# A transformer block on eight cores: the first FFN pass in two halves, with a new call order

## The chip, the cores and the metric

The kernel runs on all 8 cores of one Trainium2 chip. Each core has five engines that run their own instruction streams: TensorE (PE, matrix products), VectorE (DVE), ScalarE (ACT), GpSimd (POOL) and SyncE (SP, which here only issues DMAs). The cores share nothing but the chip: each takes 4 of the 32 sequences. The metric is device time in microseconds (us) of the slowest core, and lower is better. A run of this kernel can be told from another when they differ by about 2%.

## The reference

Input x is 32 x 512 x 256 in float32. Three steps follow one another, each added to x:

```python
x = x + 0.5 * ffn(layernorm(x), W_r, W_k, W_v, mu_r, mu_k)
x = x + attention(layernorm(x), Wq, Wk, Wv, Wo, bo)
x = x + 0.5 * ffn(layernorm(x), W_r, W_k, W_v, mu_r, mu_k)

def ffn(x, ...):                       # x_prev is x shifted by one token, zero first
    xr = mu_r * x + (1 - mu_r) * x_prev
    xk = mu_k * x + (1 - mu_k) * x_prev
    r = sigmoid(xr @ W_r.T)
    return r * (square(relu(xk @ W_k.T)) @ W_v.T)

def attention(x, ...):                 # 16 heads of 16 channels; scores are summed over tokens
    energy = einsum("nahd,nbhd->nab", q, k)          # heads against heads
    out = einsum("nab,nbsd->nasd", softmax(energy / 4), v)
    return out.reshape(n, s, c) @ Wo + bo
```

## The kernel before

Each core has B = 4 batches of S = 512 tokens by C = 256 channels, kept in SBUF (`res[b]`) from the first load to the last store. A batch is T = 4 tiles of 128 tokens; N = 2 is the number of chunks of 128 channels. There are eight FFN passes q (q = 0 to 3 before attention, 4 to 7 behind it) and four attention batches b. A pass is a chain over the engines:

- `stats` and `moments` (DVE, L690 and L701) give mean and variance, `root` (POOL, L877) the power -1/2, `normalize_f` (DVE or ACT, as `NORM_BY` says) the normalized tiles `z_f`.
- `turn_f` (PE, L357) transposes z to channels by tokens in PSUM. `scale` (ACT, L563) multiplies by mu, `mix_prev` (DVE, L737) adds the token before, out of PSUM.
- Products are made in three terms of a rounded type (fp32r): high part by high and low part of the weight, low part by the high weight. `mix_high` (ACT, L576) rounds, `mix_low` (DVE or POOL, L234) subtracts. `k_high` and `k_low` (PE, L363), `r_high` and `r_low`, `v_high` and `v_low` are the products. Weights are split alike: `split_high` on ACT, `split_low` on DVE or POOL.
- Behind k come `relu`, `square_high`, `square` (ACT) and `act_low` (DVE), behind r comes `make_gate` (ACT); `apply_gate` (DVE, L746) multiplies the v product by the gate, `add_ffn` (DVE or POOL, L271) adds it to the stream.

Attention of a batch is `gram` (z times z), `turn_a`, `turn_corner`, `gram_wk`, `scores`, `sum_scores`, `spread_attention`, `mix_v`, `heads_first`/`heads_last`, `o_high`/`o_low` on PE. Between them stand small steps on the other engines: `copy_gram_k` (ACT), `mask_scores` and `least` (DVE), `exponent` (ACT), `softmax` and `make_kron` (DVE), `mixed_v_high` (ACT), `mixed_v_low` (DVE), `turn_heads` (DVE), `heads_high`, `heads_low`. `add_attention` (DVE) adds the result, `add_bias` (POOL) the bias.

The order of the calls is written out by hand for each engine, at the end of its block: PE from L500, ACT from L655, DVE from L836, POOL from L891. Each engine runs its list strictly in order and waits on semaphores in it. A table `PSUM` (L206) says which of three PSUM tensors (`ps_a`, `ps_b`, `ps_c`, four tiles wide) each product writes and which event frees it; the fourth, `ps_d`, is attention's. Tables `NORM_BY`, `MIX_LOW_BY`, `ACT_LOW_BY`, `ADD_BY`, `BIAS_BY`, `HEADS_HIGH_BY` (L34 to L40) say which engine takes a step.

In the first pass all four tiles go through statistics, variance and power together; three are normalized by DVE and one by ACT (`normalize_first`). PE first runs `warm(29)`, 29 products of zeros, then the turns of pass 0, then `warm(8)`, then k. At the end, `PARTS` splits the last pass's output into tiles 0 and 1 together, tile 2 and tile 3; each is stored by SP as soon as it is added.

## Time and profile before

| | |
|---|---|
| time, median of 3 runs | 150.69 us (150.62 to 165.34) |
| the profiled execution | 150.84 us; span of its slowest core 149.3 us |
| spans of the eight cores | 147.5 to 149.3 us |
| busy: PE, DVE, ACT, POOL | 141.6, 120.1, 100.7, 65.7 us |
| first product of pass 0 starts, last product ends | 14.72 us, 145.50 us |

The profile is of core 5, the slowest. Busy times of PE overlap one another, because matmuls are pipelined; the distance between two starts is the better price. The chain of waits gives these distances.

### The profile page before, as it was taken

The page shows a single profiled execution, that of the slowest core. Times are in us where ns is not written, and L with a number is a line of the kernel's source. Part 1 is how long each engine was busy: PE and PEld are TensorE (multiplying, and loading weights), DVE is VectorE, ACT ScalarE, POOL GpSimd, SP SyncE. Part 2 cuts the span into 40 slices and gives each one's busy share as a digit, 9 for nine tenths or more (in the row PEclk, how much of TensorE's full clock was granted, in tenths as well). Part 3 has the DMA queues.
Part 4 walks back from the last instruction along what each step waited for, and adds up shares of the span by engine and source line. Part 5 has one row for each costly group of instructions (what it writes and reads, how often), then busy time and mean ns, then how long its engine had stood idle before and what let it go on. Part 6 is the DMA issues. An engine that isn't in the chain of part 4 may idle for free.

```text
span 149.3 us, 3628 instructions; the slowest of 8 cores (147.5 to 149.3 us)
## 1 busy us (share of the span) xinstructions
PE 141.6 (95%) x1038; PEld 133.1 (89%) x1038; DVE 120.1 (80%) x277; ACT 100.7 (67%) x172; POOL 65.7 (44%) x61
## 2 busy tenths in 40 slices
PE   6995999999999999999999999999999999999990
PEld 6995698899989999979999988999988999889990
DVE  0448999997975969997988989798887799888673
ACT  2137999998986994206993068693597967799520
POOL 1052779556395560973219537900073613700040
PEclk9999999999999999999999999999999999999999
DMA  2489940000000000000000000000000000017015
GB/s 61 110 217 289 306 151 2 0 0 4 0 2 4 0 2 0 2 4 0 4 0 0 0 2 4 0 0 0 4 2 0 0 7 0 0 34 250 2 70 211
DMA packets 5969, 6.52 MB, mean 44 GB/s; under 512 B 576, under 2 KB 5056, under 8 KB 5952
## 3 DMA queue, kind: packets, MB, share of 16 engines
q1 hardware_dynamic: 5392, 5.97, 13.3%
q10 hardware_dynamic: 560, 0.33, 0.8%
q8 instruction: 9, 0.15, 0.4%
q14 instruction: 8, 0.07, 0.1%
HBM read 4.20 MB, written 2.10 MB: 42 GB/s over the span
## 4 chain that ended last, share of the span: by engine, by line
PE 84%; DMA 7%; issue 3%; ACT 1%; DVE 1%; SPq 1%; DVEq 0%; ACTq 0%
PE ps_c L334 12%; PE ps_a L334 11%; PE ps_d L348 8%; PE ps_d L409 7%; PE ps_c L342 7%; PE ps_a L342 6%; PE ps_c L319 5%; PE ps_b L311 4%; DMA w_fr<-in_f_wr 4%; PE ps_b L334 4%; PE ps_b L319 3%; DMA res<-in_x 3%; PE ps_a L475 3%; PE ps_b L342 3%; PE ps_c L325 2%
## 5 line engine op out<-in xcount | busy, mean ns | idle before, releaser
L276 POOL TENSOR_TENSOR res<-res,gate 128x512 f32<-128x512 f32 x5 | 7.1, 1419 | 21.0 <-DVE gate L752 21.0
L699 DVE BATCH_NORM_STATS2 stats<-res 128x6 f32<-128x256 f32 x32 | 11.6, 413 | 5.8 <-DMA res<-in_x 5.6
L883 POOL TENSOR_SCALAR neg_mean<-mean_var 128x4 f32<-128x4 f32 x8 | 1.8, 228 | 27.4 <-DVE mean_var L705 27.4
L498 PE MATMUL ps_d<-blank 128*128 128x128 f32 x74 | 11.0, 321 | 1.4 <-POOL blank L891 1.4
L498 PEld LDWEIGHTS ps_d<-blank 128*128 128x128 f32 x74 | 10.8, 236 | 1.4 <-issue 1.4
L238 POOL TENSOR_TENSOR mix0r_l<-mix0r,mix0r_h 128x1024 fp32r<-128x1024 f32 x4 | 10.0, 2510 | 3.6 <-ACT mix0r_h L582 3.6
L537 ACT ACTIVATE z_f<-res,shift,rstd 128x256 f32<-128x256 f32 x20 | 10.7, 598 | 0.8 <-POOL shift L889 0.8
L409 PE MATMUL ps_d<-z_a 128*128 128x256 f32 (+1 forms) x64 | 11.3, 329 | 0.0
L409 PEld LDWEIGHTS ps_d<-z_a 128*128 128x128 f32 x64 | 10.0, 191 | 1.2 <-issue 0.3
L268 POOL TENSOR_TENSOR res<-res,bo_all 128x1024 f32<-128x1024 f32 x4 | 9.5, 2386 | 2.9 <-ACT z_a L537 2.9
L245 DVE TENSOR_TENSOR act_l<-act_k,act_h 128x1024 fp32r<-128x1024 f32 x8 | 9.7, 1216 | 1.1 <-ACT act_k L600 1.1
L238 POOL TENSOR_TENSOR mix1r_l<-mix1r,mix1r_h 128x1024 fp32r<-128x1024 f32 x3 | 8.0, 2653 | 4.7 <-ACT mix1r_h L582 4.7
L276 DVE TENSOR_TENSOR res<-res,gate 128x512 f32<-128x512 f32 (+1 forms) x12 | 9.5, 824 | 0.2
L597 ACT ACTIVATE act_h<-act_k 128x1024 fp32r<-128x1024 f32 x8 | 8.5, 1062 | 0.1
L600 ACT ACTIVATE act_k<-act_k 128x1024 f32<-128x1024 f32 x8 | 8.5, 1066 | 0.0
L642 ACT ACTIVATE prob<-ps_d,low 128x16 f32<-128x16 f32 x4 | 1.1, 274 | 11.0 <-DVE low L790 11.0
L885 POOL TENSOR_TENSOR rstd<-var,minus_half 128x4 f32<-128x4 f32 x8 | 8.3, 1037 | 0.2
L334 PE MATMUL ps_c<-w_fv_h,act_h 128*128 128x256 f32 x32 | 8.2, 288 | 0.0
L334 PE MATMUL ps_c<-w_fv_l,act_h 128*128 128x256 f32 x32 | 8.0, 283 | 0.0
L609 ACT ACTIVATE gate<-ps_a 128x1024 f32<-128x1024 f32 x5 | 5.1, 1022 | 3.5 <-PE ps_a L342 3.5
L238 POOL TENSOR_TENSOR mix1k_l<-mix1k,mix1k_h 128x1024 fp32r<-128x1024 f32 x3 | 7.2, 2401 | 0.0
L311 PE MATMUL ps_b<-constants,z_f 128*128 128x128 f32 x48 | 6.8, 275 | 0.1
(221 smaller groups left out, 507.9 us busy)
## 6 DMA issues: line engine op xcount, KB each, us to landing
res<-in_x SPq DMA_DIRECT2D x7, 256.0 KB, 7.9
out<-res SPq DMA_DIRECT2D x7, 256.0 KB, 2.7
...
```

What stands on the lines that cost most here:

```text
L238: eng.tensor_tensor(mix_l[s][j][:, :, :], mix[s][j][:, :, :], mix_h[s][j][:, :, :].bitcast(F32), ALU.subtract).then_inc(mixed_l[j][MIX_LOW ...
L245: eng.tensor_tensor(act_l[s][:, :, :], act_k[s][:, :, :], act_h[s][:, :, :].bitcast(F32), ALU.subtract).then_inc(act_l_made[ACT_LOW_BY[q]] ...
L276: eng.tensor_tensor(stream, stream, gate[q % 2][:, part, :], ALU.add).then_inc(added[ADD_BY[2 * q + h]].sem, 1)
L311: done = pe.transpose(ps[:, c * S + t * P:c * S + (t + 1) * P], z[:, t, c * P:(c + 1) * P], ident)
L319: pe.matmul(chan(ps)[:, d, :], wp[:, c, d * P:(d + 1) * P], src_h[:, c, :], start=(c == 0 and k == 0), stop=False, skip_group_check=True)
L334: pe.matmul(tok(ps)[:, t, :], src_h[:, c, t * P:(t + 1) * P], wp[:, c, :], start=(t % 2 == 0 and c == 0 and k == 0), stop=False, skip_grou ...
L342: done = pe.matmul(tok(ps)[:, t, :], src_l[:, c, t * P:(t + 1) * P], w_h[:, c, :], start=False, stop=(c == N - 1), skip_group_check=True)
L348: done = pe.matmul(out, lhs, rhs, start=(start and i == 0), stop=(stop and i == len(terms) - 1), skip_group_check=True)
L409: done = pe.matmul(out, za[:, columns.start:columns.start + P], za[:, columns], start=(t == 0 and columns.start == 0), stop=(t == T - 1), ...
L498: pe.matmul(ps_d[:, 0:P], blank[:, :], blank[:, :], start=True, stop=True)
L537: act.activation(z[:, t, :], res[b][:, t, :], ACT.Identity, scale=rstd[n, b][:, t:t + 1], bias=shift[n, b][:, t:t + 1]).then_inc(made.sem, 1)
L699: dve.bn_stats(stats_of[n, b][:, t, :], res[b][:, t, :]).then_inc(stat[n].sem, 1)
```

## The change

The first pass is handled in two halves of two tiles each: statistics, moments, variance, power, normalization, turn, scale and mix_prev of k, rounding and the k product (`first_stats`, `moments_first`, `root_first`, `normalize_first`, `turn_first`, `scale_first`, `mix_prev_first`, `mix_high_first`, `k_first`). The second half is turned into `ps_d`. All its tiles are normalized by DVE. The low part of k and everything of r and v stay whole. Beside this:

- Nine of 32 roundings are made on DVE by a new `mix_high` there, straight from PSUM.
- POOL's `mix_low`, `act_low` and `add_bias` work in two halves, and the tables give POOL all but two of the `mix_low`, two `act_low`, both adds of pass 2 and six others, and two `add_bias` instead of four.
- The last pass has one product, one gate, one add and one store for each tile, odd tiles in `ps_d`; its gate is made in two halves.
- `warm` writes to the bank of k and runs 16, 3 and 6 times instead of 29 and 8.
- All call orders and the whole `PSUM` table are new.

```diff
-MIX_LOW_BY = {"k": ["dve", "pool", "dve", "pool", "pool", "pool", "dve", "dve"], "r": ["pool", ... "pool", "dve"]}
-ADD_BY = ["dve", "dve", "pool", "pool", "pool", "dve", "dve", "pool", "dve", ...
+MIX_HIGH_BY = {"k": ["act", "act", "dve", "act", "dve", "act", "dve", "dve", "dve", "dve", "act", ...
+MIX_LOW_BY = {"k": ["dve", "pool", "pool", "pool", "pool", "pool", "pool", "dve"], "r": ["pool", ...
+ADD_BY = ["pool", "dve", "pool", "dve", "pool", "pool", "dve", "pool", "dve", ...
-    PARTS = [HALVES] * (2 * B - 1) + [[HALVES[0], slice(T - 2, T - 1), slice(T - 1, T)]]
+    PARTS = [HALVES] * (2 * B - 1) + [[slice(t, t + 1) for t in range(T)]]
...
+        turned_first = [chan(PSUM["turn_f", 0][0])[:, :, 0:S // 2], chan(ps_d)[:, :, 0:S // 2]]
...
         def mix_low(eng, q, j):
+            for part in ([slice(c, c + 1) for c in range(N)] if by == "pool" else [slice(0, N)]):
...
+            def k_first(h):
+                if h == 0:
+                    pe.wait_ge(*first_mixed_h.at(0))
+                else:
+                    pe.wait_ge(*shared_at(mixed_h["k"], MIX_HIGH_BY["k"], N - 1))
+                pe.wait_ge(*w_low_made["fk"].at(0))
+                for d in range(N):
+                    for c in range(N):
+                        for k, wp in enumerate((WH["fk"], WL["fk"])):
+                            pe.matmul(chan(ps)[:, d, COLUMNS[h]], wp[:, c, d * P:(d + 1) * P], mix_h[0]["k"][:, c, COLUMNS[h]], ...
...
-            warm(29)
+            warm(16)
-            turn_f(0, 0); turn_f(0, 1); warm(8); k_high(0, 0); k_high(0, 1); k_low(0); turn_f(1, 0); turn_f(1, 1)
-            r_high(0, 0); r_high(0, 1); r_low(0); v_high(0, 0); ...
+            turn_first(0); warm(3); turn_first(1); warm(6); k_first(0); k_first(1); k_low(0); turn_f(1, 0)
+            r_high(0, 0); turn_f(1, 1); r_high(0, 1); r_low(0); v_high(0, 0); ...
...
+            gram(1); v_high(2, 0); v_low(2, 0); v_high(2, 1); turn_corner(1); v_low(2, 1); o_high(0, 0); gram_wk(1)
+            o_low(0, 0); o_high(0, 1); o_low(0, 1); scores(1); k_high(3, 0); k_high(3, 1); sum_scores(1); k_low(3)
...
+            # ACT
+            scale_first(0, 0); scale_first(1, 0); split_high("fk"); scale_first(0, 1); mix_high_first(0)
+            scale_first(1, 1); scale(0, "r", 0); mix_high_first(1); split_high("fr"); scale(0, "r", 1)
...
+            # DVE
+            def mix_high(q, j, c):
+                dve.tensor_scalar(mix_h[s][j][:, c, 0:1], turned[:, c, 0:1], mu[:, i, c:c + 1], None, ALU.mult)
+                dve.scalar_tensor_tensor(out=mix_h[s][j][:, c, 1:S], in0=turned[:, c, 0:S - 1], ...
...
+            first_stats(0); moments_first(0); first_stats(1); moments_first(1); normalize_first(0); one_less_mu()
+            normalize_first(1); mix_prev_first(0, 0); mix_prev_first(1, 0); stats("1", 1, 0); mix_prev_first(0, 1)
+            stats("1", 1, 1); mix_prev_first(1, 1); moments("1", 1); mix_low(dve, 0, "k"); mix_prev(0, "r", 0)
+            mix_prev(0, "r", 1); normalize_f(1, 0); ...
...
+            apply_gate(2, 1); stats("a", 2, 0); stats("a", 2, 1); mix_prev(3, "r", 1); add_attention(0, 0)
+            add_attention(0, 1); mask_scores(1); stats("2", 0, 0); stats("2", 0, 1); least(1); moments("2", 0)
...
+            # POOL
+            root_first(0); root_first(1); split_low(pool, "fk"); root("1", 1); split_low(pool, "fr")
+            mix_low(pool, 0, "r"); split_low(pool, "fv"); ...
```

In the parts shown for ACT, DVE and POOL the removed orders are those of the kernel above; lines are cut where "..." stands.

## Rows read from the trace of the kernel before

**Rows 1.** Busy time by stage: stage and length, then each engine's us (instructions), granted clock, DMA.
```profile
0.00:14.70 14.70, 11.79 (x82) 11.62 (x83) 6.32 (x25) 5.37 (x9) 3.13 (x9) 1.00 0.65 167
14.70:33.30 18.60, 18.16 (x121) 16.27 (x122) 17.84 (x48) 18.23 (x29) 13.12 (x12) 1.00 0.30 96
33.30:145.50 112.20, 111.61 (x837) 105.25 (x835) 94.41 (x202) 77.09 (x136) 49.50 (x40) 1.00 0.04 13
145.50:149.30 3.80, 0.00 (x0) 0.00 (x0) 1.52 (x5) 0.00 (x0) 0.00 (x0) 1.00 0.58 207
sum 149.30, PE 141.56 PEld 133.13 DVE 120.08 ACT 100.68 POOL 65.75; mean PE 35.39 PEld 33.28 DVE 30.02 ACT 25.17 POOL 16.44
```

**Rows 2.** Chain that ended last, in order: start us, us, what, matmuls.
```profile
16.81 0.93 PE ps_b L325 x4
...
33.32 2.62 PE ps_d L409 x16
...
62.10 0.48 PE ps_c L342 x4
...
66.04 1.14 PE ps_b L319 x4
...
127.49 0.87 PE ps_b L311 x8
128.37 1.83 PE ps_a L319 x8
...
133.82 1.91 PE ps_a L334 x16
```

**Rows 3.** Timeline of DVE in the head: start us, us, instruction [idle before].
```profile
5.79 1.41 DVE L699 BATCH_NORM_STATS2 stats<-res 128x6 f32<-128x256 f32 x4 [4.59 <-DMA res<-in_x]
...
7.78 0.17 DVE L707 TENSOR_SCALAR var<-mean_var 128x4 f32<-128x4 f32 x1
9.24 1.09 DVE L718 TENSOR_SCALAR z_f<-res,mean_var,rstd 128x256 f32<-128x256 f32 x3 [1.29 <-POOL rstd L885]
...
12.21 0.75 DVE L699 BATCH_NORM_STATS2 stats<-res 128x6 f32<-128x256 f32 x2 [0.40 <-DMA res<-in_x]
12.88 1.39 DVE L742 SCALAR_TENSOR_TENSOR mix0k<-ps_a,one_minus_mu,mix0k 128x511 f32<-128x511 f32 x2
...
15.10 1.23 DVE L238 TENSOR_TENSOR mix0k_l<-mix0k,mix0k_h 128x1024 fp32r<-128x1024 f32 x1 [0.26 <-ACT mix0k_h L582]
```

**Rows 4.** Timeline of POOL in the head.
```profile
8.10 1.04 POOL L885 TENSOR_TENSOR rstd<-var,minus_half 128x4 f32<-128x4 f32 x1
...
10.53 1.27 POOL L260 TENSOR_TENSOR w_fk_l<-w_fk,w_fk_h 128x512 fp32r<-128x512 f32 x1 [1.00 <-DVE z_f L718]
```

**Rows 5.** Timeline of ACT in the head.
```profile
8.71 0.63 ACT L533 ACTIVATE w_fk_h<-w_fk 128x512 fp32r<-128x512 f32 x1 [4.57 <-DMA w_fk<-in_f_wk]
...
11.06 1.27 ACT L573 ACTIVATE mix0k<-ps_a,mu 128x512 f32<-128x512 f32 x2 [0.82 <-PE ps_a L311]
...
13.86 1.14 ACT L582 ACTIVATE mix0k_h<-mix0k 128x512 fp32r<-128x512 f32 x2
```

**Rows 6.** Timeline of PE in the head.
```profile
1.40 9.04 PE L498 MATMUL ps_d<-blank 128*128 128x128 f32 x58 [1.40 <-POOL blank L891]
...
14.72 0.47 PE L319 MATMUL ps_b<-mix0k_h,w_fk_h 128*128 128x512 f32 x1 [1.53 <-ACT mix0k_h L582]
```

**Rows 7.** Timeline of POOL from 60.7 us, beside the next group.
```profile
60.67 2.39 POOL L238 TENSOR_TENSOR mix1k_l<-mix1k,mix1k_h 128x1024 fp32r<-128x1024 f32 x1
```

**Rows 8.** Timeline of DVE and SP: the add in the middle, and the tail.
```profile
60.75 2.85 DVE L276 TENSOR_TENSOR res<-res,gate 128x512 f32<-128x512 f32 x1
...
145.59 0.75 DVE L752 SCALAR_TENSOR_TENSOR gate<-gate,ps_c 128x256 f32<-128x256 f32 x2
146.26 0.75 DVE L276 TENSOR_TENSOR res<-res,gate 128x256 f32<-128x256 f32 x2
...
143.55 4.02 SPq L302 DMA_DIRECT2D out<-res  x5
```

More of the change, by code:

```diff
@@ L520, in _ @@
[L520 to L523 removed]
+            turn_first(0); warm(3); turn_first(1); warm(6); k_first(0); k_first(1); k_low(0); turn_f(1, 0)
+            r_high(0, 0); turn_f(1, 1); r_high(0, 1); r_low(0); v_high(0, 0); v_high(0, 1); v_low(0, 0); v_low(0, 1)
@@ new lines, in _ @@
+            gram(3); heads_first(2); turn_corner(3); heads_last(2); turn_a(3); gram_wk(3); turn_f(5, 0)
+            r_high(4, 0); scores(3); turn_f(5, 1); o_high(2, 0); sum_scores(3); o_low(2, 0); o_high(2, 1)
+            o_low(2, 1); spread_attention(3); r_high(4, 1); mix_v(3); r_low(4); k_high(5, 0); heads_first(3)
+            heads_last(3); k_high(5, 1); k_low(5); turn_f(6, 0); o_high(3, 0); o_high(3, 1); o_low(3, 0)
+            o_low(3, 1); r_high(5, 0); turn_f(6, 1); r_high(5, 1); r_low(5); v_high(4, 0); v_high(4, 1); v_low(4, 0)
```

409 lines of the change are left out of this document (241 added, 168 removed).

## The prediction

> **What bounds the kernel now.** I read the table by stages first [rows 1]. From 14.7 us, where the first product of pass 0 starts, to 145.5 us PE is busy for 129.8 of 130.8 us at a granted clock of 1.00 (its 2.4 GHz level). Before lie 14.7 us in which PE only warms up and turns four tiles, behind lie 3.8 us without PE. So time can come from three places: the head, gaps inside PE's stretch, the tail. The granted clock is 1.00 in every row and has no room.
>
> Busy time hides short gaps, because matmuls overlap. The chain of waits gives undisturbed prices [rows 2]: 1.91 us for sixteen matmuls of 256 columns is 0.119 each, 1.83 for eight of 512 is 0.229, 0.87 for eight of 128 is 0.109, a gram is 2.62. An FFN pass is 12 x 0.229 + 48 x 0.119 + 0.87 = 9.3. A batch of attention is 2.62 + 0.87 (turn_a) + 12 x 0.119 (gram_wk) + 2 x 0.87 (scores, mix_v) + 48 x 0.119 (heads, o) + about 0.5 for five tiny matmuls = 12.9. Eight passes less the first turn (73.9) and four batches (51.5) make 125.4. The stretch takes 130.8, so 5.4 us are gaps. Up to the first gram at 33.32 the work is 16.8 of 18.6: 1.8 of gaps. Behind it 3.6 are left. The largest stands between 62.58 and 66.04: scores, half of k_high, turn_a and sum_scores are 0.87 + 0.92 + 0.87 + 0.1 = 2.8 of 3.5, and the next product then needs 1.14 where 0.92 is its price. That place costs 0.9. The other 2.7 are restarts of 0.1 to 0.25 each.
>
> **The head, old.** x lands at 5.7. DVE: four statistics, moments, variance at 7.95 [rows 3]; POOL's power 8.10 to 9.14 [rows 4]; z from 9.24; PE turns all four tiles; ACT scales from 11.06 [rows 5]; DVE's mix_prev only from 12.88, since stats("1", 1, 1) stands ahead of it and waits for its x [rows 3]; ACT rounds at 13.86, PE starts k at 14.72 after 1.53 of waiting [rows 6] and ends k_low at 16.81 + 0.93 = 17.74 [rows 2].
>
> **The head, new.** Hand-offs cost 0.10 to 0.15 (7.95 to 8.10, 9.14 to 9.24). *Half 0:* two statistics and two moments end at 6.85, variance 7.13. The power of two columns has no row: at most 1.04 (four columns), at least 0.17 (a plain 128x4 operation on DVE); I take 1.04, the same operation, so 7.28 to 8.32. z 8.42 to 9.15, turned 9.55. A scale of 256 columns lies between half of 0.69 and 0.69: 0.47. Both scales end at 10.45. mix_prev of 255 columns is 0.42 (the 256-column gates of [rows 8] are two in 0.75) and ends at 11.1 behind normalize_first(1); one rounding 11.25 to 11.9. But the product also needs w_fk_l: ACT now does split_high("fk") behind the two scales, 10.35 to 11.0 instead of 8.71, and POOL's 1.27 follows, to 12.4. So k_first(0) starts at about 12.5. *Half 1:* variance 8.4, power 8.55 to 9.6, z 9.7 to 10.4 (one_less_mu stands between), turned 10.8. Scales end 11.35 and 12.25, the second being queued behind the rounding of half 0. DVE has stats("1", 1, 0), mix_prev to 12.3, stats("1", 1, 1) (x there at 12.2) to 12.95, mix_prev to 13.4. ACT has both pieces of scale(0, "r", 0) before the rounding, 13.55 to 14.2. k_first(1): 14.3 to 15.45. DVE's mix_low, 1.23, ends 15.5, k_low 15.6 to 16.55. Against 17.74 this is 1.2 earlier. The one-column mix_prev lies under 0.17 and is in there at 0.15. With a power of 0.5 it is 1.6; if DVE or ACT queue 0.6 more than drawn, 0.6.
>
> Is it kept? The next turn waits for normalize_f(1, 0), on DVE behind mix_low (15.5) and four r pieces of mix_prev (1.45): z from 16.9, so PE stands from 16.55 to 17.35, as it stood before with the same tile. r_high then starts half way through the turn instead of behind it. I find gram(0) at about 32.1 instead of 33.32, so the 1.2 arrive there.
>
> **The named gap: -0.9.** DVE's add_ffn at 60.75 took 2.85 us where two adds of half its size take 0.75 [rows 8]; POOL ran a mix_low of 2.39 beside it [rows 7]. mask_scores(1), which sum_scores needs, was queued behind it. New, both adds of pass 2 are POOL's. Stats("a", 2, 1) now waits for them and stands ahead of mask_scores(1): from v_low(2, 1) DVE needs a gate 0.7, POOL's two adds 2 x 1.27 at worst, a statistic 0.4, mix_prev 0.7, two add_attention 1.3, mask 0.8, hand-offs 0.4: 6.8. PE has o, gram_wk, scores and k_high in between: 2.9 + 1.4 + 0.9 + 1.8 = 7.0. It just fits.
>
> How long such a wait lasts I read from these rows: as long as POOL's instruction, so 1.27 where its pieces are halves now (128x512, [rows 4]). Of 31 two-input operations of DVE one shows a long wait, so the sum takes 0 for new ones and leaves them to rival E. The Trainium skill, "SBUF — State Buffer", section "Who interferes with whom", speaks against the change here: a VectorE instruction with two SBUF inputs and a GpSimd one that reads SBUF share a port pair, and whoever starts first keeps it for its whole instruction. The trace agrees on the mechanism (2.85). By the rule alone, with POOL busy half of the time and each wait half a piece, 25 such DVE operations would lose 25 x 0.5 x 0.6 = 7.5 us, an estimate, of DVE's time and not of PE's.
>
> **The small gaps: -0.5.** Nine roundings (mix_high) go from ACT to DVE, each a mix_prev (0.7) plus one column; three mix_low, two act_low go to POOL, two add_bias come to DVE. In sum DVE gains about 1 us on 120.1, POOL 11 on 65.8, ACT loses 4 of 100.7 [rows 1]; none nears PE. Walking the new order with the prices above I find few waits: about 0.1 at spread_attention(0), and 0.4 at heads_first(3), where mixed_v_high(3) stands on ACT behind two squares and a rounding (2 x 1.1 + 0.6) while PE has only r_low(4) and k_high(5, 0), 1.9. A walk misses the restarts, so I take 0.5 of the 2.7, bounds 0 and 1.7.
>
> **The tail: -0.35.** Old: PE ends at 145.50 [rows 1]; two gates, then two adds on DVE, 145.59 to 147.01; SP issues the last store up to 147.57 [rows 8]. New: each tile has its own product (0.72 of PE: 6 x 0.119), the gate of tile 2 runs under the product of tile 3; the add of tile 2 ends 0.3 behind PE, gate and add of tile 3 1.15 behind it, the store is issued up to 1.75 behind, against 2.07. The adds of tiles 0 and 1 go to POOL and end before. Bounds 0 and 0.6. Products, loads and turns keep their count: 0; k_first's sixteen half-width matmuls cost 0.1, taken in.
>
> **Sum.** -1.2 - 0.9 - 0.5 - 0.35 = -2.95 against the profiled execution's 150.84 (span 149.3 and 1.5 around it): 147.9. The median shown is 150.69, 0.15 lower: 147.8.
>
> **Rivals.**
> *B, the order drains PE's small gaps too:* 1.7 of the 2.7 go. For it: DVE, ACT and POOL all have room. Against: every late wait costs a restart. 146.6.
> *C, the middle gives nothing:* the gap at 62.6 goes and as many new waits come (0.2 of slack there, DVE's nine extra roundings). Only head and tail: 149.1.
> *D, the change doesn't do what it says:* the second half decides when k ends, and it passes the same queues; w_fk_l, the second x and three ACT pieces ahead of it eat the head start. Head 0, middle 0, tail -0.35: 150.3. A fall of the granted clock belongs here as well: the warm-up shrinks from 29 calls (9.04 us, [rows 6]) to 16, and PE stands about 1.9 us before its first turn; the 1.5 us of waiting before 14.72 left the clock at 1.00, so I hold it unlikely.
> *E, slower: DVE and POOL hold each other up.* POOL gets 14 mix_low and two act_low where it had 11. For it: the 2.2 lost at 60.75. Against: POOL's large pieces are cut to halves of 1.27, and DVE's two-input operations fall from 31 to 25. Three such waits on PE's path eat the gain; five more make 147.8 + 5 x 1.27 = 154.1.
>
> **How the numbers follow.** Forecast 0.42, B 0.18, C 0.20, D 0.13, E 0.07. A measurement here tells about 2% from no change: 147.7 and 153.7. The forecast sits beside the lower bound; I give it 0.23 below and 0.19 above. Faster: 0.23 + 0.18 = 0.41. Slower: 0.05 of E. The same: 0.54. The forecast's own range is 146.9 to 148.8; down to 146.2 and up to 150.2 takes in B but its lower edge, C and half of D.
>
> **What would show it.** Right: k_first(0) at about 12.5, k_low done at 16.6, gram(0) near 32.1, no wait at sum_scores(1), store issued 1.75 behind PE. Wrong: a first half that starts at 12.5 while k_low still ends near 17.7 (D); DVE additions of over 1.5 us beside POOL's (E); PE's stretch from its first gram to its last product still 112 us (C), or under 109.5 (B); a granted clock under 1.00 before 20 us.

## The result, and the profile after

The changed kernel takes 151.55 us (median of 22 runs), the kernel before, timed beside it, 150.83 (22 runs). The ratio is 1.0062, 95% interval [1.0035, 1.0089]: 0.5 to 1.3 us slower, where 147.8 was forecast, 2.95 faster. That is inside the 2% that this forecast called "the same", but the sign is wrong, and 151.55 lies above the 150.2 at which even its wider range ends. The profile page is of core 7, which was over 2 us longer than the others in that execution; the rows here are of core 5, whose span of 149.3 us is that of the kernel before.

Busy time by stage of the changed kernel, columns as in [rows 1]; stages from start to first k product, to gram(0), to PE's last product, to the end:

```profile
0.00:11.90 11.90, 9.89 (x58) 9.41 (x58) 6.08 (x23) 4.21 (x9) 3.14 (x8) 1.00 0.65 158
11.90:32.90 21.00, 18.46 (x129) 16.51 (x129) 18.48 (x50) 19.10 (x31) 16.80 (x18) 1.00 0.37 112
32.90:146.10 113.20, 110.92 (x836) 105.49 (x836) 98.90 (x221) 74.94 (x132) 62.84 (x62) 1.00 0.05 16
146.10:149.30 3.20, 0.00 (x0) 0.00 (x0) 1.05 (x3) 0.00 (x0) 0.01 (x1) 1.00 0.47 164
sum 149.30, PE 139.28 PEld 131.41 DVE 124.51 ACT 98.26 POOL 82.78; mean PE 34.82 PEld 32.85 DVE 31.13 ACT 24.56 POOL 20.70
```

Against [rows 1] the product of pass 0 starts 2.8 earlier (0.7 of it because x landed earlier on this core), and the last stage is 0.6 shorter. But the stage up to gram(0) grew from 18.6 to 21.0, and the long one from 112.2 to 113.2, with less PE work in it. DVE is busy for 124.5 instead of 120.1, POOL for 82.8 instead of 65.75; the forecast had about 1 and 11 more, not 4.4 and 17.

The landing of x differs from core to core and run to run by up to 3 us, so from here on times count from the start of the first statistics, read from the timelines and given as the median of all eight cores of one profiled execution. "To the end" is a core's span less the start of its first statistics.

| | k_low | first v product | gram(0) | 0 to 1 | 1 to 2 | 2 to 3 | gram(3) to turn_f(7) | to PE's end | behind it | to the end |
|---|---|---|---|---|---|---|---|---|---|---|
| before | 10.93 | 16.78 | 27.48 | 19.41 | 20.23 | 19.09 | 35.44 | 18.16 | 3.79 | 143.57 |
| changed | 10.45 | 16.79 | 27.82 | 20.08 | 19.60 | 18.69 | 36.34 | 18.44 | 3.32 | 144.31 |

(0 to 1 is the time from gram(0) to gram(1), and so on; from the first v product on, PE has as many products of each size in a stage of one kernel as of the other.) The gap between gram(1) and gram(2) is gone (-0.63), and the tail is shorter (-0.47). The halves bring k_low 0.48 forward, and at the first v product nothing is left of it. Three stages got longer: up to gram(0), gram(0) to gram(1), gram(3) to turn_f(7). In each of them PE waits for DVE. Timeline of the changed kernel, core 5 (start us, us, engine, line, instruction; in brackets the idle time before it and what ended it):

```profile
25.68 1.29 POOL L297 TENSOR_TENSOR res<-res,gate 128x512 f32<-128x512 f32 x1
25.91 1.61 DVE L297 TENSOR_TENSOR res<-res,gate 128x512 f32<-128x512 f32 x1
26.93 1.75 POOL L254 TENSOR_TENSOR mix1r_l<-mix1r,mix1r_h 128x512 fp32r<-128x512 f32 x1
...
32.89 0.46 PE L458 MATMUL ps_d<-z_a 128*128 128x256 f32 x1 [0.36 <-DVE z_a L801]
...
43.65 2.60 POOL L254 TENSOR_TENSOR mix0r_l<-mix0r,mix0r_h 128x512 fp32r<-128x512 f32 x2 [0.99 <-ACT mix0r_h L652]
44.93 1.40 DVE L910 TENSOR_SCALAR spread<-prob,inv_sum 128x128 f32<-128x128 f32 x1
46.48 0.25 PE L502 MATMUL ps_d<-constants,spread 128*128 128x16 f32 x1 [0.70 <-DVE spread L910]
...
94.37 1.23 DVE L288 TENSOR_TENSOR res<-res,bo_all 128x1024 f32<-128x1024 f32 x1
94.45 2.04 POOL L1007 TENSOR_TENSOR rstd<-var,minus_half 128x4 f32<-128x4 f32 x1
96.67 1.69 DVE L801 TENSOR_SCALAR z_f<-res,mean_var,rstd 128x256 f32<-128x256 f32 x2 [1.07 <-POOL rstd L1007]
96.85 2.63 POOL L254 TENSOR_TENSOR mix0r_l<-mix0r,mix0r_h 128x512 fp32r<-128x512 f32 x2
99.33 0.35 PE L369 MATMUL ps_d<-w_k_h,gram_h 128*128 128x256 f32 x1 [1.41 <-DVE gram_l L878]
...
124.17 1.21 DVE L263 TENSOR_TENSOR act_l<-act_k,act_h 128x1024 fp32r<-128x1024 f32 x1
124.30 1.14 POOL L1011 TENSOR_TENSOR shift<-neg_mean,rstd 128x4 f32<-128x4 f32 x1 [0.20 <-POOL rstd L1007]
125.59 0.60 ACT L609 ACTIVATE z_f<-res,shift,rstd 128x256 f32<-128x256 f32 x1 [0.64 <-POOL shift L1011]
```

Alone these instructions take 0.68 (add), 0.29 (spread), 1.04 (power, [rows 4]), 0.73 (two z_f) and 0.20 (shift). Each long one began while the other of DVE and POOL was inside an instruction of its own, and ended 0.06 to 0.9 behind that one's end, always by less than its own time alone. Spread began inside the first of POOL's two pieces and came out behind the second. I call this a meeting. It works both ways: DVE's add_bias(3) holds POOL's power, then POOL's mix_low holds the second z_f, and gram_low(3), queued behind z_f, lets PE wait 1.41.

One core shows the price of such a meeting without any edit. Core 3 of the same execution, same timeline:

```profile
43.68 2.70 POOL L254 TENSOR_TENSOR mix0r_l<-mix0r,mix0r_h 128x512 fp32r<-128x512 f32 x2 [0.99 <-ACT mix0r_h L652]
44.94 0.29 DVE L910 TENSOR_SCALAR spread<-prob,inv_sum 128x128 f32<-128x128 f32 x1
```

On core 3 spread slipped in between POOL's two pieces, which then took 2.70 instead of 2.60. What lets it in is open: it started 1.26 us behind the first piece, on core 5 1.28, but core 7 also had 1.26 and took 1.42. Gram(0) to gram(1) lasts 19.0 us on core 3 and 20.1 on the seven others, and core 3 is 1.1 us ahead to the end.

### The profile page after: what moved, and what is told of

Its sections match the earlier page's. It is cut to its first block, busy times and chain, and to the rows that moved or that the text cites. A ratio compares the mean times of both kernels' runs of the same rounds, so it can differ in the third digit from the quotient of the medians.

```text
span 152.0 us, 3708 instructions; the slowest of 8 cores (148.3 to 152.0 us)
## 1 busy us (share of the span) xinstructions
PE 140.6 (92%) x1022; PEld 132.9 (87%) x1022; DVE 124.8 (82%) x294; ACT 98.3 (65%) x171; POOL 82.7 (54%) x87
## 4 chain that ended last, share of the span: by engine, by line
PE 63%; issue 8%; DVE 8%; DMA 8%; ACT 5%; POOL 4%; SPq 1%; DVEq 0%; ACTq 0%; POOLq 0%
PE ps_b L355 8%; PE ps_d L369 8%; DMA res<-in_x 8%; PE ps_c L355 6%; PE ps_d L458 5%; PE ps_c L363 5%; PE ps_b L363 4%; PE ps_a L355 4%; PE ps_a L363 3%; PE ps_a L340 2%; PE ps_c L524 2%; PE ps_c L340 2%; POOL rstd L1007 2%; PE ps_b L332 2%; PE ps_a L332 2%
## 5 line engine op out<-in xcount | busy, mean ns | idle before, releaser
L254 POOL TENSOR_TENSOR mix1r_l<-mix1r,mix1r_h 128x512 fp32r<-128x512 f32 x8 | 12.3, 1548 | 8.8 <-ACT mix1r_h L652 8.3
L297 POOL TENSOR_TENSOR res<-res,gate 128x512 f32<-128x512 f32 (+1 forms) x8 | 9.2, 1157 | 7.0 <-DVE gate L866 7.0
L254 POOL TENSOR_TENSOR mix1k_l<-mix1k,mix1k_h 128x512 fp32r<-128x512 f32 x6 | 7.7, 1295 | 9.2 <-ACT mix1k_h L652 9.2
L254 POOL TENSOR_TENSOR mix0r_l<-mix0r,mix0r_h 128x512 fp32r<-128x512 f32 x8 | 10.5, 1328 | 2.6 <-ACT mix0r_h L652 2.6
L547 PE MATMUL ps_b<-blank 128*128 128x128 f32 x50 | 10.2, 389 | 1.4 <-POOL blank L1013 1.4
L547 PEld LDWEIGHTS ps_b<-blank 128*128 128x128 f32 x50 | 9.8, 302 | 1.4 <-issue 1.4
L254 POOL TENSOR_TENSOR mix0k_l<-mix0k,mix0k_h 128x512 fp32r<-128x512 f32 x6 | 7.7, 1292 | 3.4 <-DVE mix0k L823 3.3
L680 ACT ACTIVATE gate<-ps_b 128x1024 f32<-128x1024 f32 (+1 forms) x7 | 6.2, 902 | 3.7 <-PE ps_b L363 3.7
L769 DVE BATCH_NORM_STATS2 statsa<-res 128x6 f32<-128x256 f32 x16 | 5.8, 413 | 0.8 <-POOL res L297 0.7
L801 DVE TENSOR_SCALAR z_f<-res,mean_var,rstd 128x256 f32<-128x256 f32 x12 | 5.3, 489 | 1.3 <-POOL rstd L1007 1.1
```

The source lines that it names most:

```text
L254: done = eng.tensor_tensor(mix_l[s][j][:, part, :], mix[s][j][:, part, :], mix_h[s][j][:, part, :].bitcast(F32), ALU.subtract)
L297: eng.tensor_tensor(stream, stream, gate[q % 2][:, part, :], ALU.add).then_inc(added[ADD_BY[2 * q + h]].sem, 1)
L547: pe.matmul(PSUM["k", 0][0][:, 0:P], blank[:, :], blank[:, :], start=True, stop=True)
L769: dve.bn_stats(stats_of[n, b][:, t, :], res[b][:, t, :]).then_inc(stat[n].sem, 1)
```

## The experiments

Theory: DVE and POOL hold each other up on PE's path (the forecast's rival E), and the head's gain ends in DVE's queue. Rivals: DVE has too much work with its nine extra roundings; the halves themselves; the granted clock (in D). Ratios are to the kernel before, timed beside each run. The stages are of one execution each: with the changed kernel's head untouched, gram(0) came at 27.82 to 28.05 (e1, e6, e7), so smaller differences up to there say nothing. The diffs show only the calls that move; the rest of a line is left out, and what stands behind # is a comment.

### Is it POOL's work beside DVE's?

**POOL's large operations cut to 8 columns**, in the changed kernel (e3) and in the kernel before (e4):

```diff
+                width = 8 if by == "pool" else S
-... mix_l[s][j][:, part, :] ...            # act_low, add_ffn, add_bias alike
+... mix_l[s][j][:, part, 0:width] ...
-channels_low(PSUM["k", q][0], "fk", mix_l[q % 2]["k"])      # r and v alike
+channels_low(PSUM["k", q][0], "fk", (mix_h if MIX_LOW_BY["k"][q] == "pool" else mix_l)[q % 2]["k"])
```

> The changed kernel with POOL's subtractions and additions of passes and bias (mix_low, act_low, add_ffn, add_bias) done on the first 8 columns of each piece alone; products that would read a low part made there read the rounded tile instead. So part of the computation is left out, each wait and each product stays. Theory (DVE and POOL hold each other up): DVE's stretched instructions at 25.91 (1.61) and 44.93 (1.41) take 0.7 and 0.3 again, PE's waits at gram(0) and spread_attention(0) go, and the time falls by 1.5 to 3, to 148.5 to 150. Rival (DVE too long by the nine roundings): the time falls by under 0.5.

> The same omission in the kernel before: POOL's subtractions and additions of passes and bias work on 8 columns alone, products that would read a low part made there read the rounded tile. Theory (the holding up is what the change bought with its gain): the kernel before loses only its gap at 62 to 66 us, about 0.9, and comes to 149.9 or so; with POOL's work gone from both, the changed kernel is the faster one by 1 to 2.5 us. Rival (DVE too long by the nine roundings, or the halves and the order cost by themselves): with POOL's work gone from both the changed kernel is still no faster.

Measured: the changed kernel falls from 144.31 to 141.67 to the end, by 2.64, at just the three places: gram(0) 27.34 (-0.48), gram(0) to gram(1) 18.87 (-1.21), gram(3) to turn_f(7) 35.39 (-0.95); all other stages move by less than 0.1. The kernel before falls by 0.34: its stage from gram(1) to gram(2) by 0.70, but in this execution, in which five cores instead of three waited for x of the next batch, k_low and gram(0) came 0.3 later. Against the time of the kernel before e3 is at 0.9903 [0.9865, 0.9941], e4 at 0.9949 [0.9887, 1.0011]. With POOL's work out of both, the changed kernel is the faster one by 1.6 us to the end in these executions, 0.4 of it up to gram(0); the two intervals overlap, so the times alone don't show it.

e3 takes away two things, the meetings and any lateness of POOL itself. At the three places PE waits for DVE and not for POOL, and the next runs change the meetings with POOL's work left in.

**Each meeting longer or shorter, same work**: POOL's mix_low and act_low whole (e12), or in four pieces of 128x256 (e16).

```diff
-for part in ([slice(c, c + 1) for c in range(N)] if by == "pool" else [slice(0, N)]):
+for part in [slice(0, N)]:                                   # e12
```

> The changed kernel with POOL's mix_low and act_low in one piece of 128x1024 instead of two of 128x512. Theory (an instruction that finds the other engine's running waits until that one ends): the stretched instructions of DVE get longer, up to 2.6 us instead of 1.3, the scaling of softmax(0) among them on every core, and the time rises by 1 to 3 us. Rival (it is the amount of POOL's and DVE's work, not who meets whom): within 0.5 of the changed kernel.

> The changed kernel with POOL's mix_low and act_low in four pieces of 128x256 instead of two of 128x512. One piece of 128x1024 made it 4.4 us slower. Theory (the wait lasts to the end of the other's running instruction): DVE's stretched instructions end at most 0.7 instead of 1.3 late, from x to the end falls by 0.5 to 1.5 against 144.3. Rival (the larger pieces were slow by what POOL delivers later): no gain, as POOL itself gets no faster.

Measured: whole pieces, ratio 1.0463 [1.0384, 1.0543], 4.6 us more to the end than halves on the two cores that kept the clock (148.95) and 6.3 in the median of all (150.58; the last section says why), more than the 1 to 3 expected. Timeline of e12, core 5:

```profile
47.34 2.38 POOL L254 TENSOR_TENSOR mix0r_l<-mix0r,mix0r_h 128x1024 fp32r<-128x1024 f32 x1 [1.70 <-ACT mix0r_h L652]
48.10 1.70 DVE L910 TENSOR_SCALAR spread<-prob,inv_sum 128x128 f32<-128x128 f32 x1
...
104.68 0.36 PE L369 MATMUL ps_d<-w_k_h,gram_h 128*128 128x256 f32 x1 [2.51 <-DVE gram_l L878]
```

POOL's instruction ends at 49.72, and so does spread but for 0.08; the wait at gram_wk(3) is 2.51 instead of 1.41. Four pieces give 143.37 (-0.94), 0.9979 [0.9937, 1.0022]: gram(0) to gram(1) is 18.95, the wait at gram_wk(3) 0.88, but POOL's mix_low(1, k) comes late in pieces, PE waits 0.96 for it, and gram(0) comes 0.56 later. So the loss goes with the size of POOL's pieces: 4.6 more with pieces twice as large, 0.9 less with half the size. Not all of it is meetings: in e12 too PE waits for POOL's mix_low(1, k) itself, 0.33 on core 5, where halves made it wait for nothing.

### One meeting at a time

**e1: add_bias(3) behind corner_low(3).**

```diff
-moments("2", 1); add_bias(dve, 3); normalize_f(5, 0); gram_low(3); corner_low(3); turn_heads(2)
+moments("2", 1); normalize_f(5, 0); gram_low(3); corner_low(3); add_bias(dve, 3); turn_heads(2)
```

> The changed kernel with DVE's add_bias(3) moved behind corner_low(3). In the profile of the changed kernel POOL's power for batch 1 (94.45 us) takes 2.05 us instead of 1.04 while that add runs on DVE, the tile z_f it feeds stands ahead of gram_low(3) and corner_low(3), and PE waits 1.4 us at gram_wk(3). Theory (DVE and POOL hold each other up): the power is back at 1.04, the wait at gram_wk(3) falls under 0.5, and the time falls by 0.7 to 1.2 against the changed kernel, to 150.3 to 150.9. Rival (DVE simply has too much to do after the nine extra roundings): the 1.2 us of add_bias only come later, PE waits as long at another place, and the time stays within 0.3 of the changed kernel's 151.55.

Measured: 144.83 to the end, 0.5 more; 1.0142 [1.0070, 1.0214]. The power took 1.04 again and the wait at gram_wk(3) fell from 1.41 to 0.44, but the time did not follow. PE of e1, core 6:

```profile
97.70 0.36 PE L369 MATMUL ps_d<-w_k_h,gram_h 128*128 128x256 f32 x1 [0.44 <-DVE gram_l L878]
...
100.51 0.36 PE L355 MATMUL ps_b<-w_fr_h,mix0r_h 128*128 128x256 f32 x1 [0.71 <-DVE heads_t L931]
```

The add now stands ahead of turn_heads(2), which frees the bank of the next product, and it met POOL's mix_low itself (1.56 instead of 1.23). That is nearer to what the rival said of this stretch: the wait came back at another place. **e7** puts the add further back:

```diff
-heads_high(dve, 3, copy); heads_low(3); mix_prev(6, "k", 0)
+heads_high(dve, 3, copy); heads_low(3); add_bias(dve, 3); mix_prev(6, "k", 0)
```

> The changed kernel with DVE's add_bias(3) moved further back than in the run before, behind heads_low(3), just ahead of its first reader. Behind corner_low(3) it took the wait from gram_wk(3) to the next product and to sum_scores(3), so that DVE's own queue is what sets that stretch. Theory now (DVE is full from 93 to 101 us, POOL's stretched power is 1.0 of it): gram(3) to turn_f(7) falls from 36.3 to 35.5, and the time by 0.7 to 0.9. Rival (the stretch is bound elsewhere): no change, or a new wait at o or heads of batch 3 of up to 1.2.

Measured: gram(3) to turn_f(7) 35.88 (-0.46), turn_f(7) to PE's end 18.99 (+0.55), to the end 144.47; 1.0090 [1.0028, 1.0151]. Of 1.0 won at gram_wk(3), 0.75 arrives at o of batch 3, 0.5 at v of pass 4 and nothing at k of pass 6 (PE of core 7 beside core 6 of the changed kernel). Neither theory had that. Timeline of e7, core 7:

```profile
114.50 4.02 POOL L254 TENSOR_TENSOR mix1r_l<-mix1r,mix1r_h 128x512 fp32r<-128x512 f32 x2 [2.90 <-ACT mix1r_h L652]
115.05 2.32 DVE L288 TENSOR_TENSOR res<-res,bo_all 128x1024 f32<-128x1024 f32 x1
```

At its new place the add met POOL's mix_low(5, r) and took 2.32 instead of 1.23 on all eight cores, ahead of the statistics that the last pass waits for. So this run too is a new meeting, and no measure of DVE's amount of work.

**e6: the scaling of softmax(0) on ACT.**

```diff
+            def spread_first():
+                act.wait_ge(*inv_made.at(0))
+                act.activation(spread[:, :, :], prob[:, :].unsqueeze(1).to_broadcast([P, GROUP, H]), ACT.Copy,
+                               scale=inv_sum[:, 0:1]).then_inc(spread_made.sem, 1)
-exponent(0); relu(2);
+exponent(0); spread_first(); relu(2);
```

> The changed kernel with the one scaling of softmax(0) (spread, 128x128) on ACT instead of DVE; DVE keeps the reciprocal. On core 3 of the changed kernel's profile this instruction started at the joint of POOL's two pieces of mix_low(2, r), took 0.29, and gram(0) to gram(1) lasted 19.0 us; on the others it came some 10 ns later, took 1.41, and the stretch lasted 20.1. Theory (held up by POOL's piece): all cores show 19.0 to 19.3, the time falls by 0.8 to 1.1, to about 150.6 against 151.55. Rival (DVE too long by the nine roundings): the stretch stays near 20.

Measured: gram(0) to gram(1) lasts 19.0 to 19.1 on all eight cores (-1.0), as on core 3 before; 0.3 of it is lost behind gram(3) (why is open), and gram(0) came 0.23 later in this execution. 143.91 to the end, 1.0004 [0.9948, 1.0061].

**e5: both adds of pass 0 on DVE.**

```diff
-apply_gate(0, 1); add_ffn(dve, 0, 1); mix_high(1, "r", 1); mix_prev(1, "r", 1)
+apply_gate(0, 1); mix_high(1, "r", 1); mix_prev(1, "r", 1); add_ffn(dve, 0, 0); add_ffn(dve, 0, 1)
```

> The changed kernel with both adds of pass 0 on DVE, behind mix_high(1, r, 1) and mix_prev(1, r, 1), and none on POOL. In the changed kernel DVE's add of 25.91 us ran 1.61 instead of 0.68 beside POOL's add, and gram(0) waits for what follows it. Theory (held up by POOL): stats a start about 0.3 to 0.6 earlier and gram(0) comes 0.2 to 0.5 earlier than its 27.8 us behind the landing of x; rival (DVE full): DVE has one add of 0.65 more ahead of stats a, and gram(0) comes 0.2 or more later. If POOL's next mix_low meets the adds, one of them takes about 1.3 us longer and nothing is gained.

Measured: gram(0) at 28.62, 0.8 later; 1.0117 [1.0040, 1.0193]. A miss, of the last kind that was expected: the second add met POOL's mix_low(1, r) and took 1.78 instead of 0.68 on all eight cores. The meeting stayed, and DVE has one add more ahead of the statistics.

### The meetings moved apart, and the amount of work

**e9: four movings at once**; beside the edit of e6 these:

```diff
-add_ffn(dve, 0, 1); mix_high(1, "r", 1); mix_prev(1, "r", 1); stats("a", 0, 0); stats("a", 0, 1)
+mix_high(1, "r", 1); mix_prev(1, "r", 1); stats("a", 0, 0); add_ffn(dve, 0, 1); stats("a", 0, 1)
-add_bias(dve, 3); normalize_f(5, 0); gram_low(3); corner_low(3);      # add_bias(3) to POOL, behind mix_low(4, r)
+gram_low(3); corner_low(3); normalize_f(5, 0);
-act_low(dve, 5); apply_gate(4, 0)
+apply_gate(4, 0); act_low(dve, 5)
```

> The changed kernel with only the meetings of DVE and POOL moved apart that the traces show on the path: the scaling of softmax(0) on ACT; in pass 0 DVE does mix_high, mix_prev and the first two statistics ahead of its add; gram_low(3) and corner_low(3) ahead of normalize_f(5, 0), add_bias(3) back on POOL behind mix_low(4, r); act_low(5) behind apply_gate(4, 0). Amount of work unchanged. Theory (held up): from x to the end 141.9 to 142.8 us on a core with full clock, against 144.3 of the changed kernel and 143.5 of the kernel before (gram(0) -0.4, softmax -1.0, gram_wk(3) -0.7, last turn -0.3), so 0.7 to 1.6 faster than before. Rival (DVE too long by the nine roundings): what is won at each place is lost at the next, 143.9 or more.

Measured: 143.89 to the end, 1.0001 [0.9957, 1.0045]. Gram(0) 27.41 and gram(0) to gram(1) 19.02 as wanted, but gram(3) to turn_f(7) 37.52, 1.2 more; the total is the rival's number. Timeline of e9, core 6:

```profile
93.51 2.58 POOL L254 TENSOR_TENSOR mix0r_l<-mix0r,mix0r_h 128x512 fp32r<-128x512 f32 x2
94.45 1.79 DVE L807 TENSOR_SCALAR z_f<-res,mean_var,rstd 128x256 f32<-128x256 f32 x2
...
97.35 1.27 POOL L288 TENSOR_TENSOR res<-res,bo_all 128x512 f32<-128x512 f32 x1
97.63 1.54 DVE L944 CAST heads_t_h<-heads_t 128x1024 fp32r<-128x1024 f32 x1 [0.17 <-DVE heads_t L939]
...
122.86 3.53 POOL L254 TENSOR_TENSOR mix0k_l<-mix0k,mix0k_h 128x512 fp32r<-128x512 f32 x2
123.35 1.89 DVE L263 TENSOR_TENSOR act_l<-act_k,act_h 128x1024 fp32r<-128x1024 f32 x1
```

Three new meetings, 1.06, 0.85 and 0.67 long, in place of those moved. **e13** keeps the first two movings alone, **e14** adds the third with a wait, so that POOL works where DVE reads PSUM:

```diff
-root("a", 3); root("2", 1); mix_low(pool, 4, "r"); mix_low(pool, 5, "k")
+root("a", 3); root("2", 1); pool.wait_ge(*heads_t_h_made["dve"].at(0))
+mix_low(pool, 4, "r"); add_bias(pool, 3); mix_low(pool, 5, "k")
```

> The changed kernel with two of the four movings alone: the scaling of softmax(0) on ACT, and in pass 0 mix_high, mix_prev and two statistics ahead of DVE's add. In the run with all four, gram(0) came at 27.3 and gram(0) to gram(1) lasted 19.0, but behind gram(3) new meetings took 1.2 us more (z_f 1.79, the rounding of heads 1.54, act_low(5) 1.89). Theory (each meeting has its own price where PE waits for it): 142.5 to 143.0 us from x to the end, 0.5 to 1.0 below the kernel before, ratio about 0.995. Rival (zero sum, DVE is full): 143.7 again.

> The two movings of the run before, and behind gram(3): gram_low(3) and corner_low(3) ahead of normalize_f(5, 0), add_bias(3) on POOL, and POOL waiting with mix_low(4, r) and that add until DVE has made the rounding of heads 2. So the same work as in the run with four movings, but POOL's instructions lie where DVE reads PSUM. Theory (who meets whom): z_f and the rounding take 0.73 and 0.69 again, no wait of over 0.4 at gram_wk(3), gram(3) to turn_f(7) lasts 35.2 to 35.7 against 36.3 of the changed kernel and 37.5 of the run with four, 141.3 to 142.2 from x to the end, 1.3 to 2.2 below the kernel before. Rival (DVE's amount of work): 36.3 or more.

Measured: e13 143.12 to the end, 0.9981 [0.9937, 1.0025]; e14 142.50, 0.9954 [0.9910, 0.9997], both a little later than expected. Timeline of e14, core 5:

```profile
96.01 0.73 DVE L807 TENSOR_SCALAR z_f<-res,mean_var,rstd 128x256 f32<-128x256 f32 x2
98.14 0.69 DVE L944 CAST heads_t_h<-heads_t 128x1024 fp32r<-128x1024 f32 x1 [0.17 <-DVE heads_t L939]
98.75 1.28 DVE L891 TENSOR_TENSOR zt_l<-ps_a,zt_h 128x512 fp32r<-128x512 f32 x2
99.94 1.52 DVE L948 TENSOR_TENSOR heads_t_l<-heads_t,heads_t_h 128x1024 fp32r<-128x1024 f32 x1
103.82 1.37 DVE L918 TENSOR_SCALAR spread<-prob,inv_sum 128x128 f32<-128x128 f32 x1
...
99.09 3.52 POOL L254 TENSOR_TENSOR mix0r_l<-mix0r,mix0r_h 128x512 fp32r<-128x512 f32 x2 [3.97 <-DVE heads_t_h L944]
102.57 2.52 POOL L288 TENSOR_TENSOR res<-res,bo_all 128x512 f32<-128x512 f32 x2
```

Z_f and the rounding are back at their own times, and zt_l, which reads PSUM, runs at its usual 1.28 beside POOL's piece. The wait at gram_wk(3) is gone, but gram(3) to turn_f(7) is 36.17, not the expected 35.2 to 35.7: spread of softmax(3) now meets the add. Still, e14 has the amount of work of e9 and ends 1.4 earlier: here the rival of zero sum falls. **e17** puts this spread on ACT too:

```diff
-exponent(3);
+exponent(3); spread_here(3);
```

> The run with POOL's waits, and the scaling of softmax(3) on ACT too: there it met POOL's add_bias(3), took 1.39 instead of 0.29, and PE waited 0.69 at spread_attention(3). Theory: that wait goes, 141.8 to 142.2 from x to the end, ratio about 0.992. Rival (ACT's queue pays for it, relu and scales stand behind): 142.5 again.

Measured: 35.84 there, 142.37 to the end, 0.9902 [0.9859, 0.9945]. Spread cost less than its wait, and the 0.13 to the end against e14 is too small to read. Still, with all of the change's work in it, this version is faster than both kernels, by the interval.

**e15: the nine roundings back on ACT**, the rival on DVE's amount of work:

```diff
+MIX_HIGH_BY = {j: ["act"] * 16 for j in "kr"}     # nine calls leave DVE's order and join ACT's
```

> The changed kernel with the nine roundings that it moved to DVE back on ACT. Rival (DVE is too long by them, 9 x 0.73 us): PE's waits at gram(0), spread_attention(0) and gram_wk(3) shrink and the time falls by 1 us or more. Theory (it is the meetings, and mix_high reads PSUM, so it meets nobody): no gain, the time within 1 us of the changed kernel or later, since ACT's queue gets the nine.

Measured: 147.63 to the end, 3.3 more, 1.0268 [1.0216, 1.0320]; the waits at spread_attention(0) and gram_wk(3) stay at 0.73 and 1.42. So these two waits don't come from the roundings, and the roundings are better off on DVE: here PE waits for ACT instead (0.71, 0.35 and 0.63 on core 0). That DVE has no room for more at other places is not excluded.

### The head and the clock

**e2: z of the next pass ahead of the r pieces.**

```diff
-mix_low(dve, 0, "k"); mix_prev(0, "r", 0); mix_prev(0, "r", 1); normalize_f(1, 0)
+mix_low(dve, 0, "k"); normalize_f(1, 0); mix_prev(0, "r", 0); mix_prev(0, "r", 1)
```

> The changed kernel with DVE's normalize_f(1, 0) moved ahead of the four r pieces of mix_prev of pass 0. Theory (the gain of the halves ends in DVE's queue: z for the next turn stands behind mix_low and four r pieces, and later gram(0) waits for z_a behind an add that POOL's add stretched to 1.61 us): the 0.7 us wait of PE at the first turn of pass 1 goes, the first v product starts 0.4 to 0.7 earlier, but gram(0) moves by 0.3 at most and the time by 0 to -0.4 (151.1 to 151.5). Rival (PE is the bound from there on, the head alone is late): the 0.7 us arrive at gram(0) and at the end, 150.8. Second rival (the halves themselves cost): no change at either place.

Measured: the turn comes 0.9 earlier, the r product 0.4 and the first v product 0.9 later, gram(0) 0.5 later; 1.0097 [1.0049, 1.0144]. Timeline of e2, core 0:

```profile
14.74 1.71 DVE L801 TENSOR_SCALAR z_f<-res,mean_var,rstd 128x256 f32<-128x256 f32 x2
14.84 1.46 POOL L279 TENSOR_TENSOR w_fr_l<-w_fr,w_fr_h 128x512 fp32r<-128x512 f32 x1
```

A miss, and again a meeting: the second z_f took 1.39 instead of 0.41 on all eight cores, beside POOL's split of w_fr, and the four r pieces stand behind it. What the order would bring without these 1.0 us is not shown. **e11** undoes the halves:

```diff
-first_stats(0); moments_first(0); first_stats(1); moments_first(1); ...
+stats("1", 0, 0); stats("1", 0, 1); moments("1", 0); ...             # one power, turns into ps_a
-turn_first(0); warm(3); turn_first(1); warm(6); k_first(0); k_first(1); k_low(0);
+turn_whole(0); turn_whole(1); warm(6); k_high(0, 0); k_high(0, 1); k_low(0);
```

> The changed kernel with the halves of pass 0 undone: statistics, variance, power, turn, scale, mix_prev, rounding and k product over whole tiles in ps_a, as in the kernel before, the rest as changed. Forecast of the prediction: k_low and gram(0) come 1.2 later than in the changed kernel, gram(0) at 29.0 behind the landing of x. Rival (DVE's queue behind mix_low sets the next turn, the halves bring PE nothing): k_low 0.4 to 0.5 later, first v product and gram(0) within 0.3 of the changed kernel's 16.8 and 27.8. If the waits between the halves are what lowers the clock, no core here shows under 0.994.

Measured: k_low 11.68 (+1.23), first v product 17.62 (+0.83), gram(0) 28.38 (+0.56); 1.0118 [1.0064, 1.0172]. The medians mislead here, since on five cores an instruction of DVE's head meets POOL's split of w_fk. Timeline of e11, core 5:

```profile
8.37 1.40 POOL L279 TENSOR_TENSOR w_fk_l<-w_fk,w_fk_h 128x512 fp32r<-128x512 f32 x1 [0.60 <-ACT w_fk_h L585]
8.53 1.27 DVE L756 TENSOR_SCALAR one_minus_mu<-mu 128x4 f32<-128x4 f32 x1
```

Alone this one takes 0.16; on cores 0, 3 and 6 it is the third z_f, 1.20 to 1.26 instead of 0.41. The other three cores (1, 2 and 4) have k_low at 10.97 to 11.07, the first v product at 16.91 to 17.02, gram(0) at 27.66 to 27.76: 0.5 to 0.6 later than the changed kernel, then 0.1 to 0.2 later, then 0.1 earlier (the add of pass 0 is held there too, 1.08 instead of 1.61). That is the rival's forecast: the halves bring about 0.5 at k_low, not 1.2, and next to nothing behind it. Six cores show a clock of 0.978 to 0.989 here, so it isn't the halves that lower the clock. And behind gram(3), where nothing was edited, DVE's heads_low(3) took 2.34 instead of 1.23 beside POOL's mix_low(5, r), and gram(3) to turn_f(7) is 0.8 longer.

**The clock.** In the changed kernel's profile core 7 took x at 6.41 us. Windows of that core, columns as above:

```profile
8.00:10.00 2.00, 0.37 (x2) 0.24 (x2) 1.65 (x8) 0.00 (x0) 1.39 (x2) 1.00 0.91 240
10.00:12.00 2.00, 2.00 (x13) 2.00 (x14) 1.68 (x5) 1.36 (x3) 0.13 (x2) 0.64 0.86 173
12.00:14.00 2.00, 2.00 (x11) 2.00 (x11) 1.29 (x4) 1.86 (x5) 1.15 (x1) 0.50 1.04 260
14.00:16.00 2.00, 1.51 (x13) 1.31 (x12) 1.62 (x9) 0.63 (x2) 0.02 (x1) 1.00 0.91 278
```

PE idled from 7.97 to 9.61, and was at the 1.2 GHz level (0.50) from about 10.4 to 14 us. In the profiled executions of the kernels here with `warm(16)` one to six cores average under 0.99; in that of the kernel before none does (lowest 0.994). But of the timed executions that the ratios use, 19 of 82 of the kernel before have such a core too, and 2 of 21 of the changed kernel. And core 7's lateness, 1.35 at k_low, is not the clock's:

```profile
14.27 0.75 DVE L769 BATCH_NORM_STATS2 stats<-res 128x6 f32<-128x256 f32 x2 [0.95 <-DMA res<-in_x]
```

This is stats("1", 1, 1), of the next batch, which stands in DVE's order ahead of the last mix_prev of the head. On every core of the changed kernel k_low starts 3.9 behind it (3.91 to 3.94); on core 7 it came 1.34 late, since x of that batch did. **e8** has `warm(21)` for `warm(16)`; **e10** is e9, **e18** is e17 with PE kept busy:

```diff
-warm(16)
+warm(18)
-warm(6); k_first(0); k_first(1); k_low(0); turn_f(1, 0)
+warm(6); k_first(0); warm(3, ps_c); k_first(1); warm(2, ps_c); k_low(0); warm(2, ps_c); turn_f(1, 0)
```

> The changed kernel with 21 warm-up calls ahead of the first turn instead of 16 (the kernel before has 29). On cores where x lands late (6.41 us, core 7 of the changed kernel's profile) PE idles 1.65 us before its first turn, the granted clock falls to 0.50 from 10.3 to 14 us, and the core takes 145.6 from x to its end where the others take 144.2. Theory (the clock falls on late cores): late cores show the clock at 1.00 and 144.3 or so from x to the end, early cores turn 0.5 to 0.8 later and lose at most 0.3; the slow peak of the times (152.5 to 153.3) goes. Rival (the late cores lose by something else): they keep the 1.3 us.

> The run before with PE kept busy in the head: 18 warm-up calls ahead of the first turn instead of 16, and 3, 2 and 2 calls into the free bank ps_c ahead of k_first(1), k_low(0) and turn_f(1, 0). Theory (each wait of PE of over 1.3 us between the halves lowers the granted clock on some cores, which before kept it): no core under 0.995, no core over 143.2 from x to its end, and the time of the slowest core 1 us below the run before. Rival (late cores lose by their x alone): clocks rise but the times of the slowest core are the same within 0.3.

> The run e17 with PE kept busy in the head as in e10: 18 warm-up calls, and 3, 2 and 2 calls ahead of k_first(1), k_low(0) and turn_f(1, 0). Theory (clock): no core under 0.995, and the slowest core is one of late x alone, time 0.3 to 1 below e17. Rival (x decides): the same time within 0.3.

Measured: e8 kept the clock on its two cores of late x (6.37 and 6.78), lost it on another, and comes 0.7 later at k_low; 1.0066 [1.0015, 1.0116]. In e10 and e18 no core is under 0.996, and the times are those of e9 and e17: 0.9997 [0.9953, 1.0040] and 0.9933 [0.9892, 0.9975]. In e17 core 2 (clock 0.988, k_low at 11.29) takes 142.92 to the end, in e18 core 4 (1.000, 11.22) takes 142.93: on both DVE waits for x of the next batch, 0.69 and 0.66. So the clock does fall in the head, and costs the slowest core nothing that these times can tell.

### Side by side

Medians of eight cores as above; ratio to the kernel before.

| run | k_low | gram(0) | 0 to 1 | gram(3) to turn_f(7) | to the end | ratio |
|---|---|---|---|---|---|---|
| changed | 10.45 | 27.82 | 20.08 | 36.34 | 144.31 | 1.0062 |
| e3 POOL's work out | 10.50 | 27.34 | 18.87 | 35.39 | 141.67 | 0.9903 |
| e12 whole pieces | 10.57 | 28.86 | 20.34 | 39.82 | 150.58 | 1.0463 |
| e16 quarters | 10.69 | 28.38 | 18.95 | 35.80 | 143.37 | 0.9979 |
| e9 four apart | 10.63 | 27.41 | 19.02 | 37.52 | 143.89 | 1.0001 |
| e13 two apart | 10.57 | 27.42 | 18.94 | 36.66 | 143.12 | 0.9981 |
| e14 POOL waits | 10.46 | 27.31 | 18.96 | 36.17 | 142.50 | 0.9954 |
| e17 | 10.64 | 27.44 | 18.97 | 35.84 | 142.37 | 0.9902 |

## Why the prediction was wrong, step by step

The forecast was -2.95; the stages give +0.74. By its own terms:

- **The sentence "the sum takes 0 for new ones" failed, and it carries most of the miss.** The forecast counted fewer two-input operations on DVE (25 for 31) and halved pieces on POOL, and left new meetings to rival E with 0.07. They cost 0.48 + 1.21 + 0.95 = 2.64 at the three places where e3 takes them away. E had named three such waits of 1.27 as the number that eats the gain; the waits were three, of about 0.9 on average. What the count missed: the instruction that is held needn't be a large two-input one. Spread has one input in SBUF, as have z_f and the rounding of heads, and the power and the shift are POOL's own, 128x4, held by DVE. The trace of the kernel before had such a one, off PE's path, that the count of 31 passed over; core 5:

```profile
92.93 2.36 POOL L268 TENSOR_TENSOR res<-res,bo_all 128x1024 f32<-128x1024 f32 x1 [0.91 <-ACT z_a L537]
94.72 0.61 DVE L707 TENSOR_SCALAR var<-mean_var 128x4 f32<-128x4 f32 x1
```

  This variance takes 0.17 in [rows 3].
- The Trainium skill, "SBUF — State Buffer", section "Who interferes with whom", lists copies, casts and tensor_scalar among the instructions that can take the shared pair, beside those with two SBUF inputs, and says that one with at most one SBUF input, outside the two-port modes, stays clear. The traces agree: spread 1.40 for 0.29, the cast 1.54 for 0.69, and zt_l, with one input from PSUM, an unchanged 1.28 beside POOL. The forecast used only its two-input half. Its estimate of 7.5 us of DVE's time by that rule was not PE's loss, which is 2.64.
- **"I find gram(0) at about 32.1", the head's -1.2, failed.** K_first(0) was forecast 6.8 behind x (12.5 less 5.7) and came at 6.90; k_first(1) 8.6, came at 8.75; k_low 9.9, came at 10.45, since DVE began mix_low 0.57 behind the end of ACT's rounding instead of 0.1 (why is open). The next turn was forecast at 11.65 (17.35 less 5.7) and came at 12.33, behind DVE's four r pieces and z; on core 5 of the kernel before it came at 12.10. The forecast says that PE stood there before too, "as it stood before with the same tile"; in that trace PE waited 0.15 for this turn, now 0.72. So half of the gain was missing at k_low (e11 prices the halves there at 0.5 to 0.6), and the rest went in DVE's queue ahead of the turn; whether another order there could keep it is open (e2). Without meetings (e3) gram(0) is at 27.34, 0.14 earlier than before, where the kernel before's own cores lie between 27.04 and 27.73. "Head 0" was a part of rival D, and it was the part that came true.
- **The named gap, -0.9: right in kind, smaller in size.** Gram(1) to gram(2) fell by 0.63, PE waits at sum_scores(1) no more, and e4 takes 0.70 from the old kernel at the same place: it was a meeting there too.
- **The small gaps, -0.5: covered up.** With POOL's work out the other middle stages are 0.54, 0.41 and 0.05 under the kernel before; with it two of them are 0.67 and 0.90 over it.
- **The tail, -0.35: -0.47 behind PE's end**, inside its bounds, but PE's last stage is 0.28 longer, between the turn of pass 7 and the first k product of pass 6. It is as long with POOL's work out (18.46 in e3), so no meeting makes it; the cause is open. Net -0.19.
- **The clock, "I hold it unlikely": it fell** on core 7, and in other runs also on cores whose x was not late (core 6 of e8). e18 shows no gain from holding it up, so this isn't where the time went.

Meetings 2.64 and the head's 1.06 (-1.2 to -0.14) are 3.70, and the miss is 3.69: the other terms cancel. That it fits to 0.01 is luck, as the head's share moves by some 0.3 with the landing of x. Open is which cores meet in another execution: in the eight profiled executions here where DVE makes this spread beside halves (e1, e2, e5, e7, e8, e11, e15 and the changed kernel), five of 64 cores got in at the joint.
